# Four edits to a fused attention and feed-forward kernel: the place of the masked scores, an edge regrouping over two queues, the first m_lo in pieces, and float32r passes in the first z

## The chip, the cores and the metric

One core of one Trainium2 chip runs the kernel once per launch. The metric is the device time in microseconds (us) of that launch, the median of several runs.

## The reference

The input x has 32 batches of 64 rows with 1024 columns. A conditioning network gives each batch its own 64x64 matrix and bias; the matrix mixes the rows, attention with sigmoid scores runs on the mixed rows (4 heads of 256), and its output is added to x. Then a grouped convolution along the columns, a router that picks 16 of 64 experts for a row, and a low-rank feed-forward whose 512 inner values are gated by the router:

```
c   = agg_w[b] @ x + agg_b                       # conditioned mix of the 64 rows
x1  = x + attn(c)                                # sigmoid(4*scores) under a mask, times V
h   = conv(x1) + ctx + bias                      # 4 groups, 9 taps
z   = h @ A_w.T                                  # 1024 -> 512, and 16 router columns
out = x1 + (z * gate) @ B_w.T * 2.0              # gate: softmax over the 16 best experts
```

All tensors are float32.

## The kernel before

Two batches make a pair of 128 rows, so there are 16 pairs. A step works on three pairs at once: `step(a, c, f)` has pair `a` in attention, pair `c` in the convolution and pair `f` in the feed-forward, each one pair behind the other. Every engine has its own program with the same steps, written out in the order in which it issues its work; the engines meet only in counting semaphores. Steps 0 to 3 and the last two are written out, the others are a loop. An engine takes its instructions in order, and one that waits holds up all behind it.

In a step TensorE does the y product of `a` (x times the mixing matrix, into the banks ps_y), the z product of `f` (h times A), the scores of `a`, the convolution of `c`, the m product of `a` (attention weights times the mixing matrix), the transposes of the gated z, the attention output of `a` (into ps_y again) and the out product of `f` (z times B).

The dense products run in float32r passes on split values. A value is split into a high part (a float32r copy, made by ScalarE: x_hi, a_hi, b_hi, c_hi, m_hi, zt_hi) and a low part (the difference, made by VectorE or GpSimd: x_lo, a_lo, b_lo, c_lo, m_lo, zt_lo), and three products are summed. The first z (`z_first`) is an exception: it multiplies the unsplit c_sb and a_raw in float32, since A is still being split at that time; it has two parts of 264 columns with eight products each.

VectorE's order in a step is set by its `step`: the output and residual additions, the bias of the mix (`y_out`), the router and the gated z (zg), the masked scores (attnT) and their bias sums (cprod, cvec, which need the bias mask bm), the convolution's output (c_sb), m_lo, zt_lo, and the attention output (`attn_out`, into r_sb, one instruction a head). Some places are special: in the step with pair 2 in attention (`is_first(f)`) VectorE also makes three quarters of a_lo and all of b_lo, between and around the heads.

Three semaphores matter below. `y_product` of a pair writes the ps_y banks that the attention output of the pair before it reads, so it waits for `r_rdy`:

```
wait(pe, r_rdy, (2 if is_third(pair) else n * 4 - 2) + 2 * j)
```

that is, for pair 3 (n = 3) ten heads ahead of its first half, twelve ahead of its second; each pair counts four. GpSimd makes x_lo and c_lo; in the step of `is_first(f)` it waits for cprod ahead of x_lo and for all four b_lo ahead of c_lo. And `regroup` on SyncE moves x1 to the convolution's layout in eight transfers (two batches, four groups), each with a semaphore of its own; for pairs 0 and 1 ScalarE issues a part of them.

## Time and profile before

| | |
|---|---|
| median of 3 timed runs | 353.9 us (353.83 to 353.93) |
| the profiled execution's own time | 353.48 us |
| its span (first to last instruction) | 351.6 us |
| granted TensorE clock | 1.00 in every slice |
| TensorE busy | 345.4 us, 98% |
| VectorE busy | 229.7 us, 65% |
| ScalarE busy | 84.4 us, 24% |
| GpSimd busy | 110.9 us, 32% |

The profile is of one execution. PE is TensorE, PEld its weight loads, DVE VectorE, ACT ScalarE, POOL GpSimd, SP SyncE; a q behind a name is the engine's issuing of a transfer. Lines are those of the kernel before. A timeline merges neighbouring instructions of one kind (x2, x16): the length is that of all of them, and instructions in a row overlap a little, so the distance of their starts is shorter than their lengths.

### The profile page before, as it was taken

Reading aid. Unit: us, or ns where it says so; the run is one execution under the profiler, and the core shown is the slowest. Engines: PE = TensorE matmul, PEld = TensorE weight load, DVE = VectorE, ACT = ScalarE, POOL = GpSimd, SP = SyncE. Lnnn points to the kernel's source line nnn. Section 1 sums busy time; section 2 is a strip of 40 time slices with the busy share of each in tenths; the row PEclk is TensorE's granted clock in tenths of the full one; section 3 lists DMA queues with packets and bytes.
Section 4 is the critical chain, followed back from the end, with each engine's and each line's share of the span. In section 5 each row is a group of like instructions: output and inputs, shape, how many; then the busy total and the mean of one; then the engine's idle time right before and its main releaser. Section 6 shows DMA issues by size and latency. Waiting matters only on the chain.

```text
span 351.6 us, 8063 instructions
## 1 busy us (share of the span) xinstructions
PE 345.4 (98%) x2811; PEld 320.4 (91%) x2811; DVE 229.7 (65%) x635; ACT 84.4 (24%) x169; POOL 110.9 (32%) x84
## 2 busy tenths in 40 slices
PE   7999999999999999999999999999999999999996
PEld 6789889999899999989899998989999898999895
DVE  5878997847565674756568475655847565583543
ACT  5325460402213040221304022130402213030210
POOL 4345027132242413224241322424132242411110
PEclk9999999999999999999999999999999999999999
DMA  6968545324242433414252251424225142502202
GB/s 222 363 181 251 115 152 118 87 82 88 95 77 86 103 82 88 107 58 84 79 111 78 85 111 60 82 74 111 83 86 110 55 87 76 106 5 80 42 30 91
DMA packets 41319, 35.87 MB, mean 102 GB/s; under 512 B 16400, under 2 KB 33368, under 8 KB 41304
## 3 DMA queue, kind: packets, MB, share of 16 engines
q1 hardware_dynamic: 38516, 29.82, 33.4%
q10 hardware_dynamic: 2788, 5.85, 5.0%
q8 instruction: 9, 0.15, 0.2%
q14 instruction: 6, 0.05, 0.1%
HBM read 17.65 MB, written 9.46 MB: 77 GB/s over the span
## 4 chain that ended last, share of the span: by engine, by line
PE 90%; DVE 5%; SPq 1%; DMA 1%; issue 1%; ACT 1%; POOL 0%; ACTq 0%; DVEq 0%; POOLq 0%
PE ps_c L1267 16%; PE ps_y L1206 8%; PE ps_z L1335 7%; PE ps_z L1392 7%; PE ps_z L1391 7%; PE ps_z L1396 7%; PE ps_z L1344 7%; PE ps_z L1336 7%; PE ps_y L1250 6%; PE ps_s L1224 4%; PE ps_s L1235 2%; PE ps_t L1352 2%; SPq L364 1%; DMA xg<-x_sb 1%; DVE a_lo L863 1%
## 5 line engine op out<-in xcount | busy, mean ns | idle before, releaser
L548 POOL TENSOR_TENSOR c_lo<-c_sb,c_hi 128x1024 fp32r<-128x1024 f32 x15 | 36.0, 2399 | 126.6 <-ACT c_hi L729 120.0
L1267 PE MATMUL ps_c<-toep_sb,xg 128*128 128x128 f32 x512 | 64.4, 278 | 0.4 <-DMA xg<-x_sb 0.4
L1267 PEld LDWEIGHTS ps_c<-toep_sb,xg 128*128 128x128 f32 x512 | 59.9, 191 | 1.7 <-DMA xg<-x_sb 0.5
L1335 PE MATMUL ps_z<-a_hi,c_hi 128*128 128x264 f32 x224 | 60.0, 300 | 0.0
L517 POOL TENSOR_TENSOR kT<-yT,qk 128x512 f32<-128x512 f32 (+1 forms) x32 | 32.2, 1027 | 79.0 <-DVE yT L880 79.0
L1336 PE MATMUL ps_z<-a_lo,c_hi 128*128 128x264 f32 x224 | 56.6, 283 | 0.0
L1060 DVE TENSOR_TENSOR o_sb<-ps_z,x_sb 128x512 f32<-128x512 f32 x30 | 20.7, 691 | 49.2 <-PE ps_z L1396 49.2
L1391 PE MATMUL ps_z<-b_hi,zt_hi 128*128 128x512 f32 x112 | 43.7, 390 | 0.0
L1392 PE MATMUL ps_z<-b_lo,zt_hi 128*128 128x512 f32 x112 | 43.7, 390 | 0.0
L1336 PEld LDWEIGHTS ps_z<-a_lo,c_hi 128*128 128x128 f32 x224 | 42.3, 189 | 0.0
L1335 PEld LDWEIGHTS ps_z<-a_hi,c_hi 128*128 128x128 f32 x224 | 42.2, 188 | 0.0
L680 ACT ACTIVATE q_sb<-ps_z 128x16 f32<-128x16 f32 x15 | 2.8, 184 | 124.1 <-PE ps_z L1344 120.2
L1344 PE MATMUL ps_z<-a_hi,c_lo 128*128 128x264 f32 x224 | 31.8, 284 | 0.0
L542 POOL TENSOR_TENSOR x_lo<-x_sb,x_hi 128x1024 fp32r<-128x1024 f32 x13 | 31.0, 2386 | 0.0
L1396 PE MATMUL ps_z<-b_hi,zt_lo 128*128 128x512 f32 x112 | 30.2, 390 | 0.0
L1036 DVE SCALAR_TENSOR_TENSOR r_sb<-ps_y,cvec,vb 128x256 f32<-128x256 f32 x64 | 26.7, 479 | 4.1 <-PE ps_y L1250 3.4
L1344 PEld LDWEIGHTS ps_z<-a_hi,c_lo 128*128 128x128 f32 x224 | 29.2, 188 | 0.0
L1206 PEld LDWEIGHTS ps_y<-wt_sb,x_sb 128*128 128x128 f32 x220 | 27.9, 199 | 1.5 <-issue 0.4
L914 DVE COPY rs<-ps_t 128x64 f32<-128x64 f32 x16 | 3.6, 225 | 38.5 <-PE ps_t L1283 38.4
L1206 PE MATMUL ps_y<-wt_sb,x_sb 128*128 128x128 f32 x220 | 28.2, 283 | 0.3 <-ACT wt_sb L602 0.3
L1396 PEld LDWEIGHTS ps_z<-b_hi,zt_lo 128*128 128x128 f32 x112 | 20.9, 188 | 4.3
L1391 PEld LDWEIGHTS ps_z<-b_hi,zt_hi 128*128 128x128 f32 x112 | 21.1, 188 | 3.8
(192 smaller groups left out, 570.1 us busy)
## 6 DMA issues: line engine op xcount, KB each, us to landing
out<-o_sb SPq DMA_DIRECT2D x31, 256.0 KB, 2.0
xg<-x_sb SPq DMA_DIRECT2D x121, 64.5 KB, 2.5
x_sb<-in_x SPq DMA_DIRECT2D x15, 512.0 KB, 3.5
a_raw<-in_a_t ACTq DMA_DIRECT2D x4, 528.0 KB, 6.4
b_raw<-in_b_t ACTq DMA_DIRECT2D x4, 512.0 KB, 6.1
bias_bc<-bias_d SPq DMA_DIRECT2D x31, 64.0 KB, 3.2
wk<-in_pair_w SPq DMA_DIRECT2D x2, 256.0 KB, 4.6
toep_sb<-in_toep ACTq DMA_DIRECT2D x1, 512.0 KB, 4.1
```

The source lines that it names most:

```text
L517: return nc.gpsimd.tensor_tensor(kT[:, tiles], yT[:, tiles], qk[:, tiles].unsqueeze(2).to_broadcast([P, count, P]), ALU.mult)
L542: nc.gpsimd.tensor_tensor(x_lo[par][:], x_of(pair)[:], x_hi[par][:].bitcast(F32), ALU.subtract).then_inc(xlo_rdy, 1)
L548: nc.gpsimd.tensor_tensor(c_lo[:], c_sb[:], c_hi[:].bitcast(F32), ALU.subtract).then_inc(clo_rdy, 1)
L1036: nc.vector.scalar_tensor_tensor(out=r_sb[:, h, :], in0=ps_y[h // 2][:, (h % 2) * HD:(h % 2 + 1) * HD], scalar=cvec[:, h:h + 1], in1=vb[:, ...
L1206: last = nc.tensor.matmul(out_k, x_of(pair)[:, h, half * P:(half + 1) * P], wt_sb[par][:], start=True, stop=True)
L1267: last = nc.tensor.matmul(ps_c[j][:, g * P:(g + 1) * P], xg[:, j, g, k:k + M], toep_sb[:, g, k, :], start=(k == 0), stop=(k == 1))
L1335: nc.tensor.matmul(bank, c_hi[:, q, :], a_hi[:, q, cols], start=(q == 0), stop=False)
L1336: nc.tensor.matmul(bank, c_hi[:, q, :], a_lo[:, q, cols], start=False, stop=False)
L1344: last = nc.tensor.matmul(bank, c_lo[:, q, :], a_hi[:, q, cols], start=False, stop=(q == Q - 1))
L1391: nc.tensor.matmul(ps_z[j][:], zt_hi[:, k, :], b_hi[:, k, cols], start=(k == 0), stop=False)
L1392: nc.tensor.matmul(ps_z[j][:], zt_hi[:, k, :], b_lo[:, k, cols], start=False, stop=False)
L1396: last = nc.tensor.matmul(ps_z[j][:], zt_lo[:, k, :], b_hi[:, k, cols], start=False, stop=(k == NT - 1))
```

## The change

Pair 0's second copy of the mixing matrix moves from VectorE to ScalarE, and its m_lo is made in two pieces of two heads, with a semaphore `mlo_first` for the first. In `z_first`, two of the eight products of one part and four of the other become three float32r passes each (c_hi by a_hi, c_hi by a_lo, c_lo by a_hi); for that ScalarE makes half of a c_hi and GpSimd half of a c_lo. In the step with pair 2 in attention, attnT goes ahead of zg; its bias mask, cprod and cvec (`bias_part`) go behind all four b_lo, and all four heads of `attn_out` behind them; GpSimd's x_lo waits for attnT instead of cprod. For the last pair, three of the eight regrouping transfers go to ScalarE's queue.

```diff
@@ -359,7 +362,7 @@
                 wait(sp, x1_rdy, n * 2 + 2)
                 wait(sp, c_mm, n * 2)
                 for j in range(1 if is_first(pair) else 2):
-                    for g in range(1 if is_second(pair) and j else G):
+                    for g in range(1 if (is_second(pair) or is_last(pair)) and j else G):
                         lo = j * S + g * GC
                         sp.dma_start(xg[:, j, g, 0:M + 1],
                                      x1_sb[par][lo:lo + GC, :, 0:M + 1]).then_inc(xg_in[j * G + g], 16)
...
@@ -559,8 +562,11 @@
                     pool.wait_ge(c_step, 3)
                     a_low(0)
                     bind_k((1, 0))
+                    pool.wait_ge(c0hi_rdy, 1)
+                    nc.gpsimd.tensor_tensor(c_lo[:, 0:Q // 2], c_sb[:, 0:Q // 2], c_hi[:, 0:Q // 2].bitcast(F32),
+                                            ALU.subtract).then_inc(c0lo_rdy, 1)
                 if is_first(f):
-                    pool.wait_ge(c_step, 5)
+                    pool.wait_ge(attn_rdy, 3)
                 if a is not None and not is_first(a) and not is_second(a):
                     x_low(a)
...

             def regroup_rest(pair):

-                act.wait_ge(x1_rdy, 4)
-                act.wait_ge(c_mm, 2)
+                n = number(pair)
+                act.wait_ge(x1_rdy, n * 2 + 2)
+                act.wait_ge(c_mm, n * 2)
                 for g in range(1, G):
                     lo = S + g * GC
                     act.dma_start(xg[:, 1, g, 0:M + 1],
...
                     query_out(f)
-                if is_first(f):
+                if is_first(f) or is_last(c):
                     regroup_rest(c)
                 if f is not None:
                     router_exp(f)
...
                     x_third_load()
+                    act.wait_ge(wkc_rdy, 2)
+                    nc.scalar.activation(wn_sb[0][S:P, S:P], wkc[S:P, 1], ACT.Copy).then_inc(wn0_rdy, 1)
                     agg_out(0, 0)
...
                     a_high(2)
                     a_high(3)
+                    act.wait_ge(c_rdy, 2)
+                    nc.scalar.activation(c_hi[:, 0:Q // 2], c_sb[:, 0:Q // 2], ACT.Copy).then_inc(c0hi_rdy, 1)
...
                 dve.wait_ge(wkc_rdy, form + 1)
-                for lo in ((0,), (0, S))[form]:
-                    nc.vector.tensor_copy(dst[0][lo:lo + S, lo:lo + S], wkc[lo:lo + S, form]).then_inc(done, 1)
+                nc.vector.tensor_copy(dst[0][0:S, 0:S], wkc[0:S, form]).then_inc(done, 1)
...
+            def gated(f):
+                n = number(f)
                 wait(dve, gate_rdy, n + 1)
                 wait(dve, t_mm, n)
...
-                if is_first(pair):
+                if not is_third(pair):
+                    bias_part(pair)
+
+            def bias_part(pair):
+                n = number(pair)
+                if is_first(pair) or is_third(pair):
                     bias_mask(pair, 0)
                     bias_mask(pair, 1)
                 wait(dve, bm_rdy, n * 2 + 2)
...
+                for heads in (((0, 2), (2, H)) if is_first(pair) else ((0, H),)):
+                    hs = slice(*heads)
+                    for j in range(2):
+                        rows = slice(j * S, (j + 1) * S)
+                        nc.vector.tensor_tensor(m_lo[rows, hs, rows], ps_s[rows, heads[0] * S:heads[1] * S]
+                                                .rearrange("p (h t) -> p h t", t=S),
+                                                m_hi[rows, hs, rows].bitcast(F32), ALU.subtract
+                                                ).then_inc(mlo_rdy if heads[1] == H else mlo_first, 1)
...
-                if a is not None and not is_first(a) and not is_second(a):
+                if a is not None and not is_first(a) and not is_second(a) and not is_third(a):
                     bias_mask(a, 0)
                     bias_mask(a, 1)
...
                 if f is not None:
                     router(f)
+                if is_first(f):
+                    masked(a)
+                if f is not None:
+                    gated(f)
                 if is_last(f):
                     final((f[0], 0), 1)
-                if a is not None:
+                if a is not None and not is_first(f):
                     masked(a)
...
                 if c is not None:
                     conv_out(c, 1)
                 if is_first(f):
-                    b_low(0)
-                    b_low(1)
+                    for i in range(PIECES):
+                        b_low(i)
+                    bias_part(a)
                 if is_first(a):
                     dve.wait_ge(vb_in, 16)
                 if a is not None:
-                    attn_out(a, range(2))
-                if is_first(f):
-                    b_low(2)
-                    b_low(3)
-                if a is not None:
-                    attn_out(a, range(2, H))
+                    attn_out(a, range(H))
                 if f is not None:
                     final(f, 0)
...
-                    if (h, i) == (0, 2):
+                    if (h, i) == (0, 2) and is_first(pair):
+                        pe.wait_ge(mlo_first, 2)
+                    if (h, i) == ((2, 2) if is_first(pair) else (0, 2)):
                         wait(pe, mlo_rdy, n * 2 + 2)
                     w, m = passes[i]
...
                 cols = slice(part * ZW, (part + 1) * ZW)
-                for q in range(Q):
+                bank = z_banks((0, 0))[part][:, 0:ZW]
+                split = Q // 4 if part else Q // 2
+                for q in range(split, Q):
                     pe.wait_ge(a_in[q * PIECES // Q], 16)
-                    last = nc.tensor.matmul(z_banks((0, 0))[part][:, 0:ZW], c_sb[:, q, :], a_raw[:, q, cols],
-                                            start=(q == 0), stop=(q == Q - 1))
-                    if part == 0 and q == 1:
+                    nc.tensor.matmul(bank, c_sb[:, q, :], a_raw[:, q, cols], start=(q == split), stop=False)
+                    if part == 0 and q == split + 1:
                         query_turn((0, 0))
-                    if part == 0 and q == 4:
-                        route_product((0, 0))
+                if part == 0:
+                    route_product((0, 0))
+                pe.wait_ge(c0hi_rdy, 1)
+                pe.wait_ge(a_hi_rdy, split // 2)
+                for q in range(split):
+                    nc.tensor.matmul(bank, c_hi[:, q, :], a_hi[:, q, cols], start=False, stop=False)
+                pe.wait_ge(a_lo_pool, 1)
+                for q in range(split):
+                    if q == Q // PIECES:
+                        pe.wait_ge(a_lo_rdy, 1)
+                    nc.tensor.matmul(bank, c_hi[:, q, :], a_lo[:, q, cols], start=False, stop=False)
+                pe.wait_ge(c0lo_rdy, 1)
+                for q in range(split):
+                    last = nc.tensor.matmul(bank, c_lo[:, q, :], a_hi[:, q, cols],
+                                            start=False, stop=(q == split - 1))
                 last.then_inc(z_mm, 1)
...
```

VectorE in the step with pair 2 in attention, before, from the second half of zg to the attention output (attnT are the masked scores, r_sb the heads of the attention output):

```order
L945 TENSOR_TENSOR zg<-ps_z,gate 128x264
L958 SCALAR_TENSOR_TENSOR attnT<-th,mask_st 128x256
L965 SCALAR_TENSOR_TENSOR cprod<-th,bm 128x256
L974 TENSOR_REDUCE cvec<-cprod 128x4
L991 TENSOR_TENSOR c_sb<-ps_c,bias_bc 128x8x64
L1006 TENSOR_TENSOR m_lo<-ps_s,m_hi 64x4x64 x2
L1014 TENSOR_TENSOR zt_lo<-ps_t,zt_hi 128x512
L991 TENSOR_TENSOR c_sb<-ps_c,bias_bc 128x8x64
L868 TENSOR_TENSOR b_lo<-b_raw,b_hi 128x1024 x2
L1036 SCALAR_TENSOR_TENSOR r_sb<-ps_y,cvec,vb 128x256 x2
L868 TENSOR_TENSOR b_lo<-b_raw,b_hi 128x1024 x2
L1036 SCALAR_TENSOR_TENSOR r_sb<-ps_y,cvec,vb 128x256 x2
```

The same place in the change:

```order
L970 SCALAR_TENSOR_TENSOR attnT<-th,mask_st 128x256
L957 TENSOR_TENSOR zg<-ps_z,gate 128x248
L957 TENSOR_TENSOR zg<-ps_z,gate 128x264
L1008 TENSOR_TENSOR c_sb<-ps_c,bias_bc 128x8x64
L1025 TENSOR_TENSOR m_lo<-ps_s,m_hi 64x4x64 x2
L1034 TENSOR_TENSOR zt_lo<-ps_t,zt_hi 128x512
L1008 TENSOR_TENSOR c_sb<-ps_c,bias_bc 128x8x64
L878 TENSOR_TENSOR b_lo<-b_raw,b_hi 128x1024 x4
L913 TENSOR_TENSOR bm<-mask_ts,bias_bc 64x64 x2
L982 SCALAR_TENSOR_TENSOR cprod<-th,bm 128x256
L991 TENSOR_REDUCE cvec<-cprod 128x4
L1056 SCALAR_TENSOR_TENSOR r_sb<-ps_y,cvec,vb 128x256 x4
```

attnT has moved ahead of zg; bm, cprod and cvec stand behind the four b_lo, and the four heads, which stood two and two between the b_lo, stand behind all of that.

TensorE at the first z, before (a_raw and c_sb are unsplit; ps_t takes the router's transpose and product):

```order
L1293 MATMUL ps_z<-a_raw,c_sb 128x264 x10
L1278 MATMUL ps_t<-ident,q_sb 16x128
L1293 MATMUL ps_z<-a_raw,c_sb 128x264 x3
L1283 MATMUL ps_t<-pm,qT_sb 128x64
L1293 MATMUL ps_z<-a_raw,c_sb 128x264 x3
L1224 MATMUL ps_s<-yT,kT 64x64 x16
```

The same place in the change:

```order
L1317 MATMUL ps_z<-a_raw,c_sb 128x264 x6
L1325 MATMUL ps_z<-a_hi,c_hi 128x264 x2
L1330 MATMUL ps_z<-a_lo,c_hi 128x264 x2
L1333 MATMUL ps_z<-a_hi,c_lo 128x264 x2
L1317 MATMUL ps_z<-a_raw,c_sb 128x264 x2
L1300 MATMUL ps_t<-ident,q_sb 16x128
L1317 MATMUL ps_z<-a_raw,c_sb 128x264 x2
L1305 MATMUL ps_t<-pm,qT_sb 128x64
L1325 MATMUL ps_z<-a_hi,c_hi 128x264 x4
L1330 MATMUL ps_z<-a_lo,c_hi 128x264 x4
L1333 MATMUL ps_z<-a_hi,c_lo 128x264 x4
L1244 MATMUL ps_s<-yT,kT 64x64 x16
```

Ten float32 products and eighteen float32r products stand where sixteen float32 products stood, and the router's two insertions come after the second and the fourth float32 product of the second part.

ScalarE behind the loop, at the last regrouping, before:

```order
L680 ACTIVATE q_sb<-ps_z 128x16
L683 ACTIVATE qT_sb<-ps_t 16x128
L688 ACTIVATE rs<-rs 128x64
L711 ACTIVATE zt_hi<-ps_t 128x512
L729 ACTIVATE c_hi<-c_sb 128x1024
```

The same place in the change:

```order
L687 ACTIVATE q_sb<-ps_z 128x16
L690 ACTIVATE qT_sb<-ps_t 16x128
L679 DMA xg<-x_sb 128x1x129 x3
L695 ACTIVATE rs<-rs 128x64
L718 ACTIVATE zt_hi<-ps_t 128x512
L736 ACTIVATE c_hi<-c_sb 128x1024
```

Three xg transfers stand between the router's transposed query (qT_sb) and its exponential (rs).

## Rows read from the trace of the kernel before

**Rows 1.** Page, parts 1 and 4: busy time by engine; chain by engine.
```profile
PE 345.4 (98%) x2811; PEld 320.4 (91%) x2811; DVE 229.7 (65%) x635; ACT 84.4 (24%) x169; POOL 110.9 (32%) x84
PE 90%; DVE 5%; SPq 1%; DMA 1%; issue 1%; ACT 1%; POOL 0%; ACTq 0%; DVEq 0%; POOLq 0%
```

**Rows 2.** Timeline, PE, 30 to 75 us: start, length, engine, instruction [idle before].
```profile
32.13 4.61 PE L1293 MATMUL ps_z<-a_raw,c_sb 128*128 128x264 f32 x20
39.67 1.15 PE L1224 MATMUL ps_s<-yT,kT 128*64 128x64 f32 x32
43.02 0.67 PE L1235 MATMUL ps_s<-attnT,wn_sb 128*128 128x256 f32 x2 [0.22 <-DVE attnT L958]
50.89 2.10 PE L1317 MATMUL ps_z<-b_lo,zt_hi 128*128 128x512 f32 x8
52.83 1.95 PE L1206 MATMUL ps_y<-wt_sb,x_sb 128*128 128x128 f32 x16
56.56 1.14 PE L1344 MATMUL ps_z<-a_hi,c_lo 128*128 128x264 f32 x8
```

**Rows 3.** Timeline, DVE, 38 to 55 us.
```profile
38.34 0.46 DVE L903 TENSOR_TENSOR bm<-mask_ts,bias_bc 64x64 f32<-64x64 f32 x2
42.80 0.42 DVE L965 SCALAR_TENSOR_TENSOR cprod<-th,bm 128x256 f32<-128x256 f32 x1
43.25 0.42 DVE L974 TENSOR_REDUCE cvec<-cprod 128x4 f32<-128x256 f32 x1
44.68 0.88 DVE L1006 TENSOR_TENSOR m_lo<-ps_s,m_hi 64x256 fp32r<-64x256 f32 x2 [0.42 <-ACT m_hi L704]
46.80 2.35 DVE L868 TENSOR_TENSOR b_lo<-b_raw,b_hi 128x1024 fp32r<-128x1024 f32 x2
49.06 0.87 DVE L1036 SCALAR_TENSOR_TENSOR r_sb<-ps_y,cvec,vb 128x256 f32<-128x256 f32 x2
52.12 0.87 DVE L1036 SCALAR_TENSOR_TENSOR r_sb<-ps_y,cvec,vb 128x256 f32<-128x256 f32 x2
```

**Rows 4.** Timeline, ACT, 26 to 49 us.
```profile
43.89 0.76 ACT L704 ACTIVATE m_hi<-ps_s 64x256 fp32r<-64x256 f32 x2
```

**Rows 5.** Timeline, POOL, 0 to 90 us.
```profile
23.53 2.04 POOL L517 TENSOR_TENSOR kT<-yT,qk 128x512 f32<-128x512 f32 x2 [4.15 <-DVE yT L880]
52.28 2.37 POOL L548 TENSOR_TENSOR c_lo<-c_sb,c_hi 128x1024 fp32r<-128x1024 f32 x1 [6.62 <-DVE b_lo L868]
59.06 2.39 POOL L542 TENSOR_TENSOR x_lo<-x_sb,x_hi 128x1024 fp32r<-128x1024 f32 x1
```

**Rows 6.** Timeline, DVE, at three places (23 to 26, 38 to 61 us).
```profile
24.00 1.65 DVE L903 TENSOR_TENSOR bm<-mask_ts,bias_bc 64x64 f32<-64x64 f32 x2
40.46 0.22 DVE L927 TENSOR_TENSOR rs<-rs 128x64 f32<-128x64 f32 x1
60.85 0.68 DVE L927 TENSOR_TENSOR rs<-rs 128x64 f32<-128x64 f32 x1
```

**Rows 7.** Timeline, SP, ACT, DVE and PE, 320 to 336 us.
```profile
322.16 5.05 SPq L364 DMA_DIRECT2D xg<-x_sb  x8
325.36 0.26 ACT L688 ACTIVATE rs<-rs 128x64 f32<-128x64 f32 x1 [1.35 <-DVE rs L917]
326.60 0.23 DVE L930 TENSOR_TENSOR gate<-rs 128x64 f32<-128x64 f32 x1
329.32 0.61 PE L1267 MATMUL ps_c<-toep_sb,xg 128*128 128x128 f32 x4
330.28 0.71 PE L1267 MATMUL ps_c<-toep_sb,xg 128*128 128x128 f32 x4 [0.36 <-DMA xg<-x_sb]
331.13 0.69 DVE L991 TENSOR_TENSOR c_sb<-ps_c,bias_bc 128x512 f32<-128x512 f32 x1 [0.29 <-PE ps_c L1267]
```

**Rows 8.** Timeline, all engines, 0 to 50 us.
```profile
19.47 1.66 DVE L1036 SCALAR_TENSOR_TENSOR r_sb<-ps_y,cvec,vb 128x256 f32<-128x256 f32 x4 [0.73 <-DMA vb<-vb_d]
```

**Rows 9.** Timeline, PE, 9 to 24 us.
```profile
9.59 2.90 PE L1206 MATMUL ps_y<-wt_sb,x_sb 128*128 128x128 f32 x12 [0.29 <-ACT wt_sb L602]
```

More of the change, by code:

```diff
@@ L239, in adaln_attn_ffn_kernel @@
         mlo_rdy = sem("mlo_rdy")
+        mlo_first = sem("mlo_first")
+        c0hi_rdy = sem("c0hi_rdy")
+        c0lo_rdy = sem("c0lo_rdy")
         xhi_rdy = sem("xhi_rdy")
@@ L1003, in m_low @@
                 wait(dve, ax_mm, n * 2)
-                for j in range(2):
-                    rows = slice(j * S, (j + 1) * S)
-                    nc.vector.tensor_tensor(m_lo[rows, :, rows], ps_s[rows, 0:H * S]
-                                            .rearrange("p (h t) -> p h t", h=H),
-                                            m_hi[rows, :, rows].bitcast(F32), ALU.subtract).then_inc(mlo_rdy, 1)
+                for heads in (((0, 2), (2, H)) if is_first(pair) else ((0, H),)):
[6 more added lines that the diff above has]
+                                                ).then_inc(mlo_rdy if heads[1] == H else mlo_first, 1)
             def zt_low(pair):
```

## The prediction

> **What bounds the kernel now.** I read the page's busy line and its chain of waits first: TensorE is busy for 98% of the span and carries 90% of the chain [rows 1], so the time changes only where TensorE's work changes or where it stands. Next, its instructions in order of time in the step that most edits touch, from 32 to 57 us (pair 2 in attention, pair 1 in the convolution, pair 0 in the feed-forward): it stands 0.22 us, ahead of the m product at 43.02, and nowhere else [rows 2]. Then VectorE in the same stretch [rows 3]: the reader is to see instruction behind instruction, with one wait of 0.42 us for ScalarE's m_hi [rows 4], which stands behind two b_hi copies in ScalarE's program. So VectorE is just behind TensorE here. Last come GpSimd [rows 5], VectorE's instructions that run beside it [rows 6], the end of the span [rows 7] and its start [rows 8].
>
> **Start (wn copy on ScalarE, first m_lo in four pieces).** TensorE may reach its products up to 0.3 us earlier. But pair 0's attention output begins when vb has landed, at 19.47 after 0.73 us of waiting [rows 8], and the residual and the first regrouping hang on it; vb's transfer is not touched. I take 0; bounds -0.3, and +0.2 if the four smaller instructions delay cvec past that landing.
>
> **First z.** Twenty records of the fp32 products take 4.61, 0.23 a pass, two passes a product [rows 2]. Six products less are 12 passes, 2.8 us. Added are 18 float32r passes; eight of that shape take 1.14 [rows 2], 0.12 to 0.14 each, 2.2 to 2.5 us. The stretch from 32.13 to 39.67 loses 0.2 to 0.6; I take 0.4. The half c_hi on ScalarE and the half c_lo on GpSimd (half of 2.37 [rows 5], 1.2) are hidden by TensorE's first six fp32 products, which last until about 34.9; without that cover they would cost up to 1 us.
>
> **Masked ahead of gated.** The 0.22 us at 43.02 goes. ScalarE's m_hi follows the scores and is about 0.4 earlier. The bias mask (0.46) and cprod and cvec (0.42 each) leave the places at 38.34 and 42.80 [rows 3] for one behind the fourth b_lo. GpSimd's x_lo now waits for attnT and starts earlier: no cost. TensorE would be ready for pair 3's y product at 52.83 - 0.4 - 0.22 - about 0.1 (it no longer waits for the last b_lo), 52.1.
>
> **What it then waits for.** That product writes the banks that pair 2's attention output reads, and waits for heads 0 and 1. Before, these are done at 49.06 + 0.87 = 49.9, three us early; only heads 2 and 3, at 52.12 + 0.87, are tight, and they are needed half a product later. In the change all four heads stand behind four b_lo and the bias part. VectorE does not get there early, because it must still wait for m_hi: m_lo goes from 44.68 to 44.28, the first b_lo from 46.80 to 46.40. Each b_lo takes (49.06 - 46.80)/2 = 1.13, so the slot behind the fourth is 50.92 and its end 51.0. The bias part is 0.46 + 0.42 + 0.42 and three hand-overs of 0.03 (as 42.80 to 43.25): 1.39. Heads 0 and 1: 52.3 to 53.2; TensorE starts near 53.25, 0.4 later than before. This is the least that the order costs there.
>
> **Beside GpSimd.** The full c_lo of pair 1 starts just behind the last b_lo (at 52.28, released by b_lo [rows 5]; the last b_lo, 2.35 - 1.13 = 1.22 long, ends 0.09 after the instruction behind it has begun at 52.12), in the change at 51.1, and runs 2.37, to 53.45. Before, it lies beside heads 2 and 3, which keep their 0.87. Now it lies beside the bias mask and cprod, each with both inputs in SBUF. Rows 6 show what such instructions do: two bias masks beside kT take 1.65 for the usual 0.46 and end at 25.65, kT at 25.57; the router's comparison beside x_lo takes 0.68, for 0.22 alone, and ends at 61.53, x_lo at 61.45. They end 0.08 behind the GpSimd instruction: they are held, not slowed. The first mask slips in with the tail of b_lo; the second is held to 53.5; cprod and cvec (0.45 each) put the heads at 54.45 and the release at 55.35. TensorE starts near 55.4: +2.55. Should both masks slip in and only cprod be held, it is 55.1: +2.3. I take +2.5; the ends are +0.4 (nothing held) and +2.7 (c_lo itself stretched).
>
> The Trainium skill (SBUF — State Buffer, Who interferes with whom) says that a VectorE instruction with two SBUF inputs and a GpSimd instruction that reads SBUF exclude each other for the whole instruction, whichever issues first. The trace agrees for tensor_tensor (0.68 for 0.22); no row shows a scalar_tensor_tensor such as cprod beside GpSimd. By the rule cprod alone would give +2.3; by the rows alone, with both masks through, +0.4.
>
> **Behind it.** Pair 3's residual, scores and router keep their distance to TensorE, whose z product of pair 1 (six us) lies between. The router is held by x_lo as before, up to 0.3 longer: I add 0.1 (0 to 0.3). No other step changes its order.
>
> **End.** SyncE issues eight transfers in 5.05, 0.63 each, the last near 326.6, and TensorE stands until 330.28 for it [rows 7]. With five there and three on ScalarE, whose free time before the router's exponential is 1.35, the three end at about 325.9; the exponential slips from 325.36 by some 0.55 us and ends near 326.2, and its user on VectorE starts at 326.60 [rows 7]: no cost. Even with 3.6 us to land (326.6 to 330.2) the last is there by 329.3. TensorE would go on 0.45 behind 329.32, where the four records ahead of it end: 0.5 less. The convolution's output on VectorE waited only 0.29 for it [rows 7], so at least that is gained; I take -0.4 (-0.29 to -0.51).
>
> **Sum.** 0 + 2.5 + 0.1 - 0.4 = +2.2; the z passes and the 0.22 are inside the 2.5, since TensorE waits there in any case. The profiled execution took 353.48 (span 351.6 and 1.9 around it), so 355.7; the median of the timed runs is 0.4 above it, which gives 356.1.
>
> **Rivals.**
> 1. Nothing is held (not slower). c_lo would have to take the port behind cprod: GpSimd starting at 52.0 instead of 51.1 decides it. Then +0.4 at the y product and -0.4 at the end: 353.9. For it speaks only that no row shows cprod beside GpSimd; against it the three instructions in rows 6 that ended only behind GpSimd's. Chance 0.18.
> 2. Held, and TensorE's clock falls in the pause. It would stand from 52.1 to 55.4. The trace shows the slow level only near the start: twelve records of the y product in 2.90 at 9.59 [rows 9], against sixteen in 1.95 at 52.83 [rows 2], 0.24 against 0.12 each, the levels of 1.2 and 2.4 GHz. If as many records run slow again behind the pause, 12 times 0.12 is +1.4, hence 357.5. Against it: the granted clock is at its full value in every slice of the page, and no pause in the dense part of this trace is longer than 0.36, so nothing here tests it. Chance 0.10. The Trainium skill (TensorE: Matmul & The Clock Gate, Why this matters for your kernels) warns of such gaps between bursts; no run here shows one.
> 3. The heads are not what TensorE waits for (faster). Then it keeps 0.4 + 0.22 + 0.1 and the end's 0.4: 352.8. The code speaks against it: the y product's wait counts r_sb of pair 2. It needs VectorE 1.2 us earlier, for which m_hi would have to be. Chance 0.06.
> 4. The end gains nothing, because landing and not the queue is slow: 356.5. Chance 0.04.
>
> **Numbers.** The forecast of 356.1 has 0.62, 355.6 to 356.6 by its own terms. What a measurement here can tell from no change is 0.2%, 0.7 us: 353.2 to 354.6. Rival 3 is faster and rival 1 with a good start (0.03); rival 1 otherwise the same (0.15, and 0.01 of the rest); all else is slower: 0.09, 0.16, 0.75. The range reaches down to rival 1 with a little to spare, 353.5, and up to rival 2, 357.5.
>
> **What would show it.** In the profile of the change: TensorE idle some 3 us ahead of the y product at about 55, released by r_sb; one bias mask or cprod of over 2 us near 51, beside c_lo; no wait ahead of the m product near 42.3; the z stretch near 7.1 us; no wait for xg at the end. The forecast is wrong if bias mask and cprod keep their 0.22 and 0.42 there, or if m_hi comes a microsecond earlier.

## The result

The changed kernel takes 357.71 us (median of six runs, 355.92 to 358.65), the kernel before in the same session 353.80 (353.46 to 353.93). The ratio is 1.0107, 95% interval 1.0082 to 1.0132: slower by 1.1%, 0.2 us beyond the upper end of the predicted range. The profiled execution took 357.17, 3.69 more than that of before; its span is 355.2, 3.6 more. One of 35 later runs of the kernel before took 688.36 us, and the ratios of experiments 8, 10, 11 and 13 leave it out.

Page of the changed kernel: span, busy time, granted clock by slice, chain by engine (beside [rows 1]):

```profile
span 355.2 us, 8066 instructions
PE 346.4 (98%) x2817; PEld 322.0 (91%) x2817; DVE 231.3 (65%) x636; ACT 85.0 (24%) x171; POOL 112.3 (32%) x85
...
PEclk9999998999999999999999999999999999999999
...
PE 91%; DVE 5%; ACT 1%; issue 1%; ACTq 0%; POOL 0%; DVEq 0%; POOLq 0%
```

Busy shares and chain look much as before. The one new digit in the row of the clock is the 8 in the seventh slice, at 53 to 62 us. The whole loss lies there and in the pause just ahead of it. Timeline of the changed kernel, TensorE, 30 to 64 us (start, length, instruction, idle time before and its releaser) [rows 2]:

```profile
32.06 2.83 PE L1317 MATMUL ps_z<-a_raw,c_sb 128*128 128x264 f32 x12
...
39.12 1.15 PE L1244 MATMUL ps_s<-yT,kT 128*64 128x64 f32 x32
...
42.09 0.60 PE L1255 MATMUL ps_s<-attnT,wn_sb 128*128 128x256 f32 x2
...
49.82 1.97 PE L1353 MATMUL ps_z<-b_lo,zt_hi 128*128 128x512 f32 x8
55.17 3.65 PE L1226 MATMUL ps_y<-wt_sb,x_sb 128*128 128x128 f32 x16 [3.38 <-DVE r_sb L1056]
58.58 0.37 PE L1371 MATMUL ps_z<-a_hi,c_hi 128*128 128x264 f32 x1
```

Up to 49.82 all is faster: the first z takes 7.06 us (32.06 to 39.12) instead of 7.54, the wait ahead of the m product is gone, and the last part of the output product starts 1.07 earlier than before. Then TensorE stands 3.38 us for r_sb. When y_product of pair 3 comes, its sixteen products take 3.65 instead of 1.95: work that the change did not touch. What TensorE waited for, on VectorE [rows 3] and on GpSimd [rows 5], same stretch; the second mask has a row of its own in a narrower window:

```profile
43.94 0.88 DVE L1025 TENSOR_TENSOR m_lo<-ps_s,m_hi 64x256 fp32r<-64x256 f32 x2 [0.85 <-ACT m_hi L711]
...
46.05 4.62 DVE L878 TENSOR_TENSOR b_lo<-b_raw,b_hi 128x1024 fp32r<-128x1024 f32 x4
50.59 2.60 DVE L913 TENSOR_TENSOR bm<-mask_ts,bias_bc 64x64 f32<-64x64 f32 x2
53.23 0.43 DVE L982 SCALAR_TENSOR_TENSOR cprod<-th,bm 128x256 f32<-128x256 f32 x1
53.69 0.42 DVE L991 TENSOR_REDUCE cvec<-cprod 128x4 f32<-128x256 f32 x1
54.15 1.66 DVE L1056 SCALAR_TENSOR_TENSOR r_sb<-ps_y,cvec,vb 128x256 f32<-128x256 f32 x4
```

```profile
50.84 2.36 DVE L913 TENSOR_TENSOR bm<-mask_ts,bias_bc 64x64 f32<-64x64 f32 x1
```

```profile
50.75 2.36 POOL L551 TENSOR_TENSOR c_lo<-c_sb,c_hi 128x1024 fp32r<-128x1024 f32 x1 [6.59 <-DVE b_lo L878]
```

The first mask slips in (0.21). The second begins 0.09 behind c_lo, takes 2.36 instead of 0.21, and ends at 53.20, 0.09 behind c_lo's end at 53.11. Everything behind it, cprod, cvec and the heads, keeps its usual length and comes 2.1 us late. Why y_product itself is slow is read from the table by stretches (us; busy time and instructions of PE, PEld, DVE, ACT, POOL; granted clock; DMA share; GB/s):

```profile
51.80:55.10 3.30, 0.00 (x0) 0.00 (x0) 3.20 (x6) 0.00 (x0) 1.32 (x1) 1.00 0.00 0
55.10:55.60 0.50, 0.43 (x2) 0.46 (x3) 0.50 (x2) 0.00 (x0) 0.00 (x0) 0.58 0.00 0
55.60:56.10 0.50, 0.50 (x4) 0.50 (x4) 0.50 (x2) 0.00 (x0) 0.00 (x0) 0.50 0.00 0
...
57.60:58.10 0.50, 0.50 (x5) 0.50 (x4) 0.50 (x1) 0.00 (x0) 0.00 (x0) 0.50 1.05 385
58.10:58.60 0.50, 0.50 (x5) 0.50 (x4) 0.45 (x3) 0.00 (x0) 0.00 (x0) 0.51 1.04 365
58.60:60.00 1.40, 1.40 (x13) 1.40 (x13) 1.29 (x2) 0.00 (x0) 0.55 (x1) 1.00 0.21 53
```

From 55.1 to 58.6 the granted clock is 0.50, the level of 1.2 GHz, and behind it 1.00 again. TensorE did nothing in the 3.3 us before. So the pause costs twice: once as waiting, once as work at half speed.

At the end, the last regrouping over two queues does what was forecast [rows 7] (timelines of SyncE, ScalarE and TensorE, 318 to 345 us):

```profile
326.11 3.17 SPq L367 DMA_DIRECT2D xg<-x_sb  x5
```

```profile
327.75 1.89 ACTq L679 DMA_DIRECT2D xg<-x_sb  x3
329.69 0.26 ACT L695 ACTIVATE rs<-rs 128x64 f32<-128x64 f32 x1 [1.73 <-DVE rs L929]
```

```profile
333.26 1.06 PE L1289 MATMUL ps_c<-toep_sb,xg 128*128 128x128 f32 x8
334.11 0.50 PE L1427 MATMUL ps_z<-b_hi,zt_hi 128*128 128x512 f32 x1
...
339.00 1.25 PE L1380 MATMUL ps_y<-a_hi,c_lo 128*128 128x264 f32 x8
```

The eight products run through without a wait for xg. Behind them 0.58 is gained, and at 339.00 0.2 is given back, since c_lo of the last pair now comes just too late.

The sum of the profiled execution compares TensorE's starts with those of the kernel before: first z -0.07; y_product 23.11 behind it instead of 20.70, +2.41; y_product's own time to the next row 3.41 instead of 1.70, +1.71; the step behind it -0.11; from the last convolution to the last group of products 21.65 instead of 21.99, -0.34. Together +3.60, the difference of the spans.

### The profile page after: what moved, and what is told of

It is laid out like the page before. It is cut to its first block, busy times and chain, and to the rows that moved or that the text cites. A ratio compares the mean times of both kernels' runs of the same rounds, so it can differ in the third digit from the quotient of the medians.

```text
span 355.2 us, 8066 instructions
## 1 busy us (share of the span) xinstructions
PE 346.4 (98%) x2817; PEld 322.0 (91%) x2817; DVE 231.3 (65%) x636; ACT 85.0 (24%) x171; POOL 112.3 (32%) x85
## 4 chain that ended last, share of the span: by engine, by line
PE 91%; DVE 5%; ACT 1%; issue 1%; ACTq 0%; POOL 0%; DVEq 0%; POOLq 0%
PE ps_c L1289 16%; PE ps_y L1226 8%; PE ps_z L1371 8%; PE ps_z L1380 8%; PE ps_z L1372 8%; PE ps_z L1428 7%; PE ps_z L1427 7%; PE ps_z L1432 7%; PE ps_y L1272 6%; PE ps_s L1244 5%; PE ps_s L1255 2%; PE ps_t L1388 2%; DVE b_lo L878 1%; DVE a_lo L873 1%; PE ps_z L1226 1%
## 5 line engine op out<-in xcount | busy, mean ns | idle before, releaser
L1226 PEld LDWEIGHTS ps_y<-wt_sb,x_sb 128*128 128x128 f32 x220 | 29.4, 209 | 5.1 <-issue 4.2
L1226 PE MATMUL ps_y<-wt_sb,x_sb 128*128 128x128 f32 x220 | 29.9, 294 | 3.7 <-DVE r_sb L1056 3.4
```

The costliest lines, as they stand in the source:

```text
L1226: last = nc.tensor.matmul(out_k, x_of(pair)[:, h, half * P:(half + 1) * P], wt_sb[par][:], start=True, stop=True)
```

## The experiments

Each execution's start differs by up to a microsecond (the first z starts between 32.06 and 32.99 us in the profiles of these runs, by when the first regrouping's xg lands). So for the step of pair 2 the measure is the distance from the first z's start to y_product of pair 3: 20.70 before, 23.11 changed. Medians are compared with the kernel before on the same chip. The clock given with a run is the granted clock's mean over that execution: 3.5 us at 0.50 in 355 make 0.995.

**1. c_lo behind cprod.**

```diff
                 if is_first(f):
                     pool.wait_ge(b_lo_rdy, PIECES)
+                    pool.wait_ge(c_step, 5)
                 if c is not None and not is_first(c):
                     conv_low(c)
```

> One edit to the changed kernel: in the step of pair 2, GpSimd's full c_lo also waits for cprod, so it cannot start until the bias part is through. Theory (the port is what held the second bias mask for 2.1 us, and the 3.4 us pause then lowered TensorE's clock): the two masks take 0.46 again, y_product of pair 3 starts near 52.9 instead of 55.17, after a wait of about 1.2 us instead of 3.38, and takes 1.95; 353.2 in the profiled execution, near 353.5 as a median, with no run at a mean clock below 1.000. Rival A (the mask is slow for its place behind b_lo, not for c_lo): mask 2.1 us again, time unchanged near 357.5. Rival B (any pause of a microsecond here lowers the clock): mask 0.46, but y_product takes over 2.5 us: 354 to 355.

Measured: 354.07 against 353.98, ratio 1.0002 (0.9993 to 1.0011), eleven runs at clocks of 0.999 and 1.000. VectorE, GpSimd and TensorE:

```profile
51.50 0.46 DVE L914 TENSOR_TENSOR bm<-mask_ts,bias_bc 64x64 f32<-64x64 f32 x2
```

```profile
52.55 2.36 POOL L551 TENSOR_TENSOR c_lo<-c_sb,c_hi 128x1024 fp32r<-128x1024 f32 x1 [7.50 <-DVE cprod L983]
```

```profile
53.93 2.02 PE L1227 MATMUL ps_y<-wt_sb,x_sb 128*128 128x128 f32 x16 [1.23 <-DVE r_sb L1057]
```

With c_lo out of the way both masks take 0.46 and the distance falls from 23.11 to 20.96. Starting c_lo 0.9 us later (19.58 instead of 18.69 behind the first z) takes away the whole loss. Rival A is out. A pause of 1.23 did not lower the clock: rival B is out. The time is 0.6 over the expectation. The order brings no gain over before even without the hold (20.96 against 20.70), but that distance is only 0.1 over the expected one (52.9 less 32.06); why the rest of the gain did not come is not shown.

**2 and 3. Work for TensorE in the pause.**

```diff
                 if is_first(f):
                     out_first()
+                    keep_busy(27)      # 13 in the second run
```

> One edit to the changed kernel: behind the first output product TensorE does 27 products of a constant by itself into a bank that is free there (as the warm-up at the start does), about 3.2 us of work that fills the 3.38 us of waiting ahead of pair 3's y_product. Nothing else is changed, the output neither. Theory (the hold costs 2.3, the clock's fall another 0 to 2.7, and it falls because TensorE stands): y_product starts at 55.2 as before this edit but takes 1.95 instead of 3.65; every run at a mean clock of 1.000, median near 355.7, and the spread of the runs (2.7 us in the changed kernel) down to some 0.5. Rival (the slow y_product has another cause, such as its operands or the banks it writes): 3.65 again, near 357.5.

Measured: 358.64, clocks 0.999 and 1.000. TensorE:

```profile
52.21 6.19 PE L1153 MATMUL ps_t<-ones 128*128 128x128 f32 x54
58.24 1.95 PE L1226 MATMUL ps_y<-wt_sb,x_sb 128*128 128x128 f32 x16
```

The expectation of the time was wrong by the size of the filler: 27 products of float32 are 54 passes and ran past the release. But y_product is back at 1.95. The clean form has 13:

> The filler of the run before this one was twice too long (27 products of float32 are 54 passes, 6.2 us, so TensorE was still at it 2.5 us after the heads were ready). Here it is 13 products, 26 passes, about 3.0 us: it ends 0.3 us before the heads are ready. Theory (the pause lowers the clock, and only that makes y_product slow): y_product starts where it does in the changed kernel and takes 1.95, mean clock 1.000 in every run, median 355.9 and runs within 1 us of each other. Rival (y_product is slow for another reason, or the clock falls all the same): 3.65 and a spread of 2 to 3 us, near 357.5.

Measured: 356.35 (356.08 to 357.32), 0.4 over the expected median, all five runs at 1.000. They spread over 1.24, a little more than the expected 1:

```profile
51.90 3.06 PE L1153 MATMUL ps_t<-ones 128*128 128x128 f32 x26
55.45 2.02 PE L1226 MATMUL ps_y<-wt_sb,x_sb 128*128 128x128 f32 x16 [0.48 <-DVE r_sb L1056]
```

The distance is 23.11 as in the changed kernel, to the hundredth, and y_product takes 2.02. The release, the operands and the banks are the same; only TensorE's idle time is 0.48 instead of 3.38. So the slow y_product is the clock's, and the clock's part of the loss is 357.73 (next run, same chip) less 356.35, 1.4 us on the medians.

**4. The changed kernel again.**

> The changed kernel once more, unedited, beside the others on the same chip, to have enough of its runs: theory (hold certain, fall of the clock not): no run below 355.7, those with a mean clock of 1.000 within 0.5 of 356.0, those with 0.995 spread from 357 to 359. Rival (one cause for both): the times form one group, with no tie to the clock.

Measured: 357.73. Its runs, and those of the first session:

```
first session: 357.17 0.995 | 358.12 0.995 | 355.92 1.000 | 357.31 0.995 | 358.11 0.995 | 358.65 0.995
second:        357.84 0.995 | 355.92 1.000 | 357.37 0.995 | 357.96 0.995 | 357.86 0.995 | 357.63 0.995
```

There are two groups, as the theory said: ten runs with a mean clock of 0.995 between 357.17 and 358.65, two with 1.000 at 355.92 both times. The forecast of 356.1 describes the second group; two runs of twelve were in it. In this second profile the wait is 3.37 again, and y_product is slow but for its end:

```profile
55.67 3.41 PE L1226 MATMUL ps_y<-wt_sb,x_sb 128*128 128x128 f32 x16 [3.37 <-DVE r_sb L1056]
```

The next row starts 3.17 behind it, instead of 1.70 before: +1.47, where the first profile had +1.71.

**5. All edits but the order.** VectorE and GpSimd in the step of pair 2 as before (gated z first, masks early, cprod and cvec behind attnT, heads in halves, x_lo behind cprod); start, z passes and end as changed.

```diff
                 if f is not None:
                     router(f)
-                if is_first(f):
-                    masked(a)
                 if f is not None:
                     gated(f)
...
                 if is_first(f):
-                    for i in range(PIECES):
-                        b_low(i)
-                    bias_part(a)
+                    b_low(0)
+                    b_low(1)
...
-                    attn_out(a, range(H))
+                    attn_out(a, range(2))
+                if is_first(f):
+                    b_low(2)
+                    b_low(3)
+                if a is not None:
+                    attn_out(a, range(2, H))
```

> The changed kernel with the order of the step of pair 2 put back on VectorE and GpSimd (gated z ahead of masked scores, bias part ahead of b_lo, heads in halves, x_lo behind cprod); start, first z in float32r passes and last regrouping stay as changed. Theory (VectorE's chain from the a_lo on, then x_lo, sets this step, so the shorter z only makes TensorE wait longer for attnT): y_product of pair 3 near 52.75, wait ahead of the m product 0.22 up to about 0.7, gain at the last regrouping 0.3 to 0.4: 353.1 profiled, 353.4 median. Rival (the z passes are worth their 0.55 by themselves): 352.6 profiled, 352.9 median.

Measured: 353.87 against 353.98, ratio 0.9998 (0.9989 to 1.0006). TensorE:

```profile
43.98 0.67 PE L1256 MATMUL ps_s<-attnT,wn_sb 128*128 128x256 f32 x2 [0.87 <-DVE attnT L970]
...
53.66 1.95 PE L1227 MATMUL ps_y<-wt_sb,x_sb 128*128 128x128 f32 x16
```

The whole slowdown hangs on the order. The z passes alone are worth nothing here: the half microsecond they save comes back as waiting for attnT, 0.87 instead of 0.22, and the distance is 20.75. The expected 353.4 was missed; each loop step took 20.58 in this profile instead of 20.55, 0.37 over the loop, about what the end gains. That is one execution; why the median gained 0.1 and not the 0.4 of the end is not shown.

**6. Masks early, cprod and cvec late.** The two masks of pair 2 back ahead of the router:

```diff
-                if is_first(pair) or is_third(pair):        # bias_part
+                if is_first(pair):
...
-                if a is not None and not is_first(a) and not is_second(a) and not is_third(a):
+                if a is not None and not is_first(a) and not is_second(a):
                     bias_mask(a, 0)
```

> One edit to the changed kernel: the two bias masks of pair 2 go back to their old place ahead of the router; cprod and cvec stay behind the four b_lo. Theory: attnT and zg are 0.46 later, which m_hi does not feel, since ScalarE's two b_hi stand ahead of it until 43.2; behind the last b_lo cprod (0.42) issues at once and slips in ahead of c_lo, cvec has one input and is not held: heads 0 and 1 at 52.4, y_product of pair 3 starts near 52.4, 0.4 earlier than in the kernel before, and takes 1.95. With 0.35 at the end: 352.7 profiled, 353.0 median, faster than both kernels. Rival A (c_lo takes the port ahead of cprod): cprod held to 53.4, y_product near 54.8, 355 or more. Rival B (the router's 0.46 comes through on TensorE): y_product near 52.9, 353.5.

Measured: 353.77, ratio 1.0007 (0.9984 to 1.0030), not the gain that the theory gave. Ten of twelve runs lie between 353.14 and 354.48, two at 356.34 (clock 1.000) and 357.65 (0.995). The profiled one:

```profile
51.67 0.42 DVE L982 SCALAR_TENSOR_TENSOR cprod<-th,bm 128x256 f32<-128x256 f32 x1
```

```profile
43.37 0.67 PE L1255 MATMUL ps_s<-attnT,wn_sb 128*128 128x256 f32 x2 [0.37 <-DVE attnT L970]
...
53.60 2.02 PE L1226 MATMUL ps_y<-wt_sb,x_sb 128*128 128x128 f32 x16 [0.33 <-DVE r_sb L1056]
```

cprod slips in ahead of c_lo as expected, but in this profile the masks' 0.46 ahead of the router comes through to TensorE (rival B): distance 20.79.

**7 to 9. Is cprod held as well?** The prediction left that open. Three instructions were put between the last b_lo and cprod of the kernel of 6, so that c_lo starts first: a memset of 128x256, one of 128x512, and a sum over 128x512.

```diff
                         b_low(i)
+                    nc.vector.memset(spare[:], 0.0)         # 256, then 512 columns
                     bias_part(a)
...
                         b_low(i)
+                    dve.wait_ge(c_rdy, 4)                   # third form
+                    nc.vector.reduce_sum(spare[:], c_sb[:, 0:4, :], AX.X)
                     bias_part(a)
```

> The kernel with the masks ahead of the router, and a memset of a spare tile (128x256) between the last b_lo and cprod, so that c_lo surely takes the port first. It settles what a scalar_tensor_tensor with two SBUF inputs does beside GpSimd's subtract, which no row of the kernel before shows, and whether the two late runs of the kernel without the memset (356.3 and 357.7 against 353.3 to 354.5) are c_lo winning a close race. Theory: cprod ends 0.1 us behind c_lo, 2.2 us long or more instead of 0.42; y_product near 22.7 us behind the first z's start; 355.5 to 358 in every run. Rival (only tensor_tensor is held): cprod 0.42, y_product near 21, 353.6.

> In the run with a memset of 128x256 cprod began 0.11 us behind c_lo, took 0.36, and c_lo 2.70 instead of 2.37: cprod was not held, or c_lo had not taken the port yet. Here the memset is of 128x512, so cprod begins some 0.3 us later, well inside c_lo. Theory A (a scalar_tensor_tensor with two SBUF inputs is not held by GpSimd's subtract, unlike tensor_tensor; they share): cprod under 0.6, c_lo about 2.7, y_product 0.3 later than in that run, 354. Theory B (it is held once c_lo is under way): cprod near 2.0, ending 0.1 behind c_lo, y_product 1.5 to 2 later, 355.5 or more.

> The kernel with the masks ahead of the router, and in place of a memset a sum over 128x512 of c_sb into four spare columns (one input in SBUF, about 0.7 us) between the last b_lo and cprod. The two runs with a memset left cprod unheld, but c_lo's record grew there by 0.33 and 0.58, as if it had only got the port when the memset and cprod were through, so they did not try cprod inside c_lo. Theory A (cprod is held like the mask once c_lo has the port, and that was the cause of the two late runs, 356.3 and 357.7): c_lo 2.37 as ever, cprod 1.7 to 1.9 instead of 0.42, ending 0.1 behind c_lo; every run between 355 and 358. Theory B (a scalar_tensor_tensor is not held): cprod 0.42, and 354.3 to 354.8 in every run, by the 0.7 of the sum.

Measured: 353.69 (353.40 to 354.51) against 353.49, 354.24 (353.53 to 354.60) against 353.37, and 359.50 (358.24 to 360.03) against 353.92. The three kernels in that order, VectorE and GpSimd together:

```profile
51.85 0.27 DVE L1131 MEMSET spare<- 128x256 f32 x1
51.93 2.70 POOL L552 TENSOR_TENSOR c_lo<-c_sb,c_hi 128x1024 fp32r<-128x1024 f32 x1 [6.16 <-DVE b_lo L879]
52.04 0.36 DVE L983 SCALAR_TENSOR_TENSOR cprod<-th,bm 128x256 f32<-128x256 f32 x1
```

```profile
51.58 0.48 DVE L1131 MEMSET spare<- 128x512 f32 x1
51.60 2.96 POOL L552 TENSOR_TENSOR c_lo<-c_sb,c_hi 128x1024 fp32r<-128x1024 f32 x1 [6.15 <-DVE b_lo L879]
51.98 0.36 DVE L983 SCALAR_TENSOR_TENSOR cprod<-th,bm 128x256 f32<-128x256 f32 x1
```

```profile
50.75 0.68 DVE L1132 TENSOR_REDUCE spare<-c_sb 128x4 f32<-128x512 f32 x1
50.91 2.37 POOL L552 TENSOR_TENSOR c_lo<-c_sb,c_hi 128x1024 fp32r<-128x1024 f32 x1 [6.17 <-DVE b_lo L879]
51.35 2.22 DVE L983 SCALAR_TENSOR_TENSOR cprod<-th,bm 128x256 f32<-128x256 f32 x1
```

The two memset runs looked like the rival (cprod 0.36 behind c_lo's start), and read alone they would have settled it the wrong way. But c_lo's record is longer there, by most of the time that VectorE still went on behind its start: cprod ends 0.47 and 0.74 behind that start, and c_lo is 0.33 and 0.59 longer than 2.37. In experiment 6, where cprod started 0.16 ahead of c_lo and ended 0.26 behind its start, c_lo took 2.50. So a longer c_lo goes with a VectorE that is still at work behind its start. Behind a sum, which has one SBUF input, c_lo keeps its 2.37, and cprod takes 2.22 instead of 0.42, though it started only 0.44 behind c_lo, against 0.38 behind the longer memset. It is held as the mask is. TensorE then, in the same run:

```profile
55.08 3.65 PE L1229 MATMUL ps_y<-wt_sb,x_sb 128*128 128x128 f32 x16 [2.60 <-DVE r_sb L1057]
```

The distance is 22.87, and after 2.60 of standing the clock fell too (3.65 for y_product; 0.995 in three of four runs). All four runs lie above the expected 355 to 358; in the profiled one every loop step takes 20.72 instead of 20.55, about 2 us over the loop, with the products of 512 columns at 395 ns instead of 390. Why is not known.

**10. Masks early and c_lo late.** Experiments 6 and 1 together.

```diff
-                if is_first(pair) or is_third(pair):        # bias_part
+                if is_first(pair):
...
                     pool.wait_ge(b_lo_rdy, PIECES)
+                    pool.wait_ge(c_step, 5)
```

> The kernel with the two masks ahead of the router, and c_lo waiting for cprod as in the first experiment, so that nothing can be held behind b_lo. It is for the two late runs (356.3, 357.7) among the twelve of the kernel without that wait. Theory (in those runs c_lo took the port first): none of twelve above 354.6, all at a clock of 0.999 or 1.000, median 353.3 to 353.7. Rival (another cause, such as a late load of b): one or two late runs again.

Measured: 353.46 (353.07 to 354.08), ratio 1.0000 (0.9991 to 1.0009), distance 20.55. No late run in twelve, against two in twelve without the wait. That fits a close race between cprod and c_lo, whose loss experiment 9 priced; but none in twelve can also be chance, and no late execution was profiled, so it is not shown.

**11. The end alone.** Only the last regrouping over two queues, on the kernel before.

```diff
-                    for g in range(1 if is_second(pair) and j else G):
+                    for g in range(1 if (is_second(pair) or is_last(pair)) and j else G):
...
-                if is_first(f):
+                if is_first(f) or is_last(c):
                     regroup_rest(c)
```

> The kernel before with the last regrouping over two queues and nothing else. Theory: no wait for xg ahead of the last four convolution products, first output product of the last pair 0.4 to 0.55 earlier behind the convolution's start, of which c_hi and c_lo of the last pair give back up to 0.2; 0.3 to 0.4 less in all, ratio 0.999. Rival (nothing comes through): ratio 1.000.

Measured: 353.27 against 353.37, ratio 0.9998 (0.9987 to 1.0010). In the trace the eight products run through here too, and from the last convolution to the last group of products it is 21.61 instead of 21.99. The gain of 0.38 is in the trace, and within what the timed runs cannot tell from nothing.

**12 and 13. A version without the hold.** Pair 2's masks get a buffer of their own and are done a step earlier, in a wait of VectorE; cprod stands between attnT and the gated z, cvec behind the first c_sb, x_lo behind cprod. In the second run the first z is that of the kernel before besides (the last part of the diff).

```diff
+        bm2 = sb("bm2", [P, S])
...
-                    pool.wait_ge(attn_rdy, 3)
+                    pool.wait_ge(c_step, 5)
...
                 if is_second(a):
                     bias_mask(a, 0)
                     bias_mask(a, 1)
+                    bias_mask((1, 0), 0)
+                    bias_mask((1, 0), 1)
...
                 if is_first(f):
                     masked(a)
+                    bias_part(a)
...
                     conv_out(c, 0)
+                if is_first(f):
+                    bias_sum(a)
...
                         b_low(i)
-                    bias_part(a)
...
-                for q in range(split, Q):
+                for q in range(Q):
                     pe.wait_ge(a_in[q * PIECES // Q], 16)
```

> The changed kernel with the bias part taken off the stretch behind b_lo: pair 2's two bias masks get a buffer of their own and are done one step earlier, in VectorE's wait of 1.1 us for pair 1's tanh, cprod goes between attnT and the gated z, cvec behind the first c_sb in the wait for m_hi, and GpSimd's x_lo waits for cprod again. Theory: behind the last b_lo the heads come at once, 0.9 us later the first two are done; y_product of pair 3 starts 20.1 us behind the first z's start (before 20.70, changed 23.11) with at most 0.3 us of waiting, TensorE at full clock in every run: 352.9 median, 0.3% faster than before. Rival A (x_lo, now 0.45 later, or the gated z sets attn_x instead): no better than 20.7 and 353.5. Rival B (the early masks are held beside pair 1's kT and delay attnT there): the first z itself starts later by up to 1 us, 354.

> The kernel with the masks in the gap, with the first z as in the kernel before (all products float32, no half c_hi and half c_lo). It tells what the float32r passes are worth once VectorE's order no longer sets the step. Theory: TensorE's first z takes 7.54 instead of about 7.0, attnT and x_lo are then waited for less, y_product 20.2 to 20.5 behind the first z's start instead of 20.24: within 0.3 of that kernel, near 353.0. Rival (TensorE is the bound there): y_product near 20.8, 353.4.

Measured: 352.89 against 353.49, ratio 0.9983 (0.9973 to 0.9993), and without the z passes 353.24 against 353.37, ratio 0.9996 (0.9985 to 1.0007). VectorE and TensorE of the first:

```profile
51.80 1.65 DVE L1058 SCALAR_TENSOR_TENSOR r_sb<-ps_y,cvec,vb 128x256 f32<-128x256 f32 x4
```

```profile
32.99 2.83 PE L1323 MATMUL ps_z<-a_raw,c_sb 128*128 128x264 f32 x12
...
53.23 1.95 PE L1232 MATMUL ps_y<-wt_sb,x_sb 128*128 128x128 f32 x16
```

TensorE of the second, with the old z:

```profile
32.21 4.61 PE L1316 MATMUL ps_z<-a_raw,c_sb 128*128 128x264 f32 x20
...
52.27 2.00 PE L1227 MATMUL ps_y<-wt_sb,x_sb 128*128 128x128 f32 x16
```

The heads come straight behind the last b_lo, TensorE waits for nothing there, and the distances are 20.24 and 20.06. The first of the two is faster than both kernels, by 0.17% and, against the changed kernel's 357.73 on that chip, by 1.35%. The z passes shorten nothing in this order either; which of the two is faster the times, taken on two chips, do not tell.

## Why the prediction was wrong

- **The step that failed is the clock.** The forecast took the pause of some 3 us and left the clock's fall behind it out of the sum, at nothing: rival 2 was what happened, at 0.10. It was set low because no pause in the dense part of the trace was longer than 0.36, which is a missing test and not evidence against. The full clock in every slice was no evidence either: the page of the profile before has a 9 there also for the slice in which twelve products took 0.24 each [rows 9]. And rows 9 show the slow level in use, not a fall: products were slow from the first on (eight at 1.07 took 2.07). Experiment 3 shows the cause, experiment 4 its frequency: ten of twelve runs, at a cost of 1.71 and 1.47 in the two profiles.
- **Its price was about right, and the range left it no room.** Twelve slow records at 0.12 gave rival 2 its +1.4. Measured were +1.71 in the first profile, +1.47 in the second, and 1.4 on the medians. The range's upper end stood on rival 2's point value, and the median fell 0.2 beyond it. The Trainium skill (TensorE: Matmul & The Clock Gate, Why this matters for your kernels) warns of idle gaps between bursts of products; the trace agrees, with 0.50 behind 3.38 of standing.
- **The hold was right.** The second mask was said to be held to 53.5, the heads to start at 54.45, y_product at 55.4, +2.5; measured 53.20, 54.15, 55.17, +2.34. All three came about 0.3 early, since VectorE's first b_lo began at 46.05 and not at 46.40. Experiment 1 shows that c_lo is the cause. Rival 1 (nothing held), the likeliest one at 0.18, did not occur.
- **cprod was left open and is held too** (2.22, experiment 9). The +2.3 given for cprod alone does not come out of the prediction's own terms: 53.5, then cvec and two heads (0.45 and 0.9) make a start at 54.95, +2.1. The Trainium skill (SBUF — State Buffer, Who interferes with whom) has the two engines exclude each other for a whole instruction when VectorE reads two inputs from SBUF and GpSimd reads SBUF as well; the trace of experiment 9 agrees for cprod (2.22 for 0.42), that of the changed kernel for the mask (2.36 for 0.21).
- **TensorE's readiness.** It was to be ready at 52.1; it was at 51.8. GpSimd's x_lo was rightly booked as no cost: before, it ended at 45.66, just ahead of the attention output's products at 45.71; starting at 41.79 instead of 43.29, it let them move up with the m product, to 44.67.
- **First z.** It was forecast at -0.4 and measured at -0.48. That it would lie inside the wait was right; experiments 5 and 13 show no gain from it in the other orders either.
- **Start.** It was forecast at 0 and measured at -0.07, for another reason than given: the heads of pair 0 no longer waited for vb (they began at 19.12, not 19.47), TensorE's next y product started 0.39 earlier, and at 28.41 the m product behind the first convolution was 0.05 later than before. Between them the convolution stood 0.2 for xg, so its landing took the gain back. That is one execution of each kernel: the first z began at 32.06 to 32.99 in the thirteen profiles with the changed start, at 32.13 and 32.74 in the two with the old one. No run has the start's edits alone, so that near-hit is partly luck, and what they are worth stays open.
- **Behind it.** It was forecast at +0.1 and measured at -0.11. The router moved by 4.0 us and x_lo by 2.4 only, so the comparison that x_lo had held (0.68 [rows 6]) takes 0.23 now.
- **End.** It was forecast at -0.4; the traces show -0.34 and, in experiment 11, -0.38. The exponential slipped by 0.39, not 0.55.

## What to carry to other kernels

Price a pause of the bounding engine twice: what it waits, and how fast it is when it goes on. Where a two-input VectorE instruction is moved behind the release of a GpSimd one, ask which of them gets there first; here one wait on the GpSimd side took away the whole loss. And before shortening an engine's work, look at what it waits for next: in experiment 5 half a microsecond less in the z product was 0.65 more of waiting.

## What the runs showed of the hardware

- The clock falls behind a pause in most executions, not in all: 3.4 us of standing lowered it in ten of twelve runs, 2.60 in three of four, 1.23 in none of eleven (each length is that of the profiled execution).
- With a VectorE memset and cprod around its start, GpSimd's subtract has a longer record (2.70 and 2.96 instead of 2.37), as if it started on time and got its data late; behind a sum it does not (2.37). The memset was not run without cprod, so its own part is not shown. A delay put in for an experiment can itself change which of two engines goes first.
- A held instruction ends behind the GpSimd one by somewhat less than its own length: 0.09 for the mask of 0.21, 0.29 for cprod of 0.42 (51.35 + 2.22 against 50.91 + 2.37).
- In some executions every step of the loop is longer, 20.58 or 20.72 instead of 20.55, with TensorE never idle there and the granted clock at 1.00. The step of 20.58 does not go with the kernel: the changed kernel had 20.55 in one profile and 20.58 in the other. The 20.72 was seen in one profile alone. The cause is not known.
